# Attention and feed-forward kernel: the first two key groups in four shared chunk transfers

### What is the reference?

```python
# per sequence: x [128, 512], ctx [128, 512], mask [128, 128]; 32 heads of 128; all float32
def xattn(h, ctx, mask):
    h1 = rmsnorm(h) * ln_weight
    q, k, v = h1 @ w_q.T, ctx @ w_k.T, ctx @ w_v.T        # w_*: [4096, 512]
    score = q @ k.T + position_bias                       # per head, no scaling
    prob = where(mask, softmax(where(mask, score, -inf)), 0)
    return h + (prob @ v) @ w_out.T                       # w_out: [512, 4096]

def ffn(h):
    return (silu((h @ Wg.T) * ag) * ((h @ Wu.T) * au)) @ Wd.T * ad   # inner width 1376

x = x + xattn(layernorm(x), ctx, mask)
x = x + ffn(layernorm(x))
```

### What does the change do?

The columns that `ctx`, `k0`, `x` and `k1` fill become one tile `first`, filled by four transfers: `ctx` with chunk 0 of both `k0` and `k1`; chunk 1 of both; `x` and its small rows with chunk 2 of both; chunk 3 of both. TensorE multiplies `k0` and `k1` together, chunk by chunk, each into its own bank, and the 4 products between them are gone. `v0` and `q0` keep their place in the queue and come in two half transfers each, with a semaphore of their own for the first half. The first item that reuses a buffer and the second both wait for `k1`'s last product. The two fill lists are new.

```diff
-SECOND_PRODUCTS = 4
-FIRST_LOADS = 2
+PAIR = 2
+PAIR_WIDTH = PAIR * D
+CTX_AT = 0
+PAIR_AT = [DC * S, DC * S + PAIR_WIDTH, DC * S + 2 * PAIR_WIDTH + XW, DC * S + 3 * PAIR_WIDTH + XW]
+X_AT = DC * S + 2 * PAIR_WIDTH
+FIRST = DC * S + XW + DC * PAIR_WIDTH
+BEGIN = [range(CTX_AT, PAIR_AT[1]), range(PAIR_AT[1], X_AT), range(X_AT, PAIR_AT[3]), range(PAIR_AT[3], FIRST)]
+WITH_CTX, WITH_X = 0, 2
+HALVED = [("v", 0), ("q", 0)]
-HI_FILL = [0, 0, 0, 2, 2, 0, 3, 0, 1, 0, 2, 2, 0, 1, 1, 1, 1, 0, 2, 0, 2, 2, 2, 0, 0, 2, 0, 2, 2, 2, 0, 1, 1, 0, 2,
-           2, 0, 2, 0, 0, 3, 0, 1, 3, 0, 2, 1, 0, 2, 0, 2, 1, 1, 2, 2, 4, 4, 2, 2, 4, 0, 0]
-LO_FILL = [0, 0, 0, 2, 2, 4, 2, 2, 0, 4, 2, 4, 2, 2, 4, 0, 1, 3, 5, 1, 2, 2, 2, 5, 1, 2, 1, 1, 1, 2, 3, 2, 1, 2, 2,
-           1, 2, 3, 0, 1]
+HI_FILL = [0, 0, 0, 1, 3, 1, 1, 0, 2, 0, 2, 2, 0, 1, 1, 1, 1, 0, 2, 0, 2, 1, 1, 2, 0, 2, 1, 1, 0, 4, 0, 0, 3, 1, 0,
+           0, 1, 1, 2, 2, 1, 1, 0, 3, 0, 2, 1, 0, 2, 0, 2, 1, 2, 1, 2, 5, 3, 3, 0, 0, 5, 0]
+LO_FILL = [0, 0, 0, 2, 2, 4, 2, 2, 0, 4, 4, 2, 2, 3, 1, 2, 2, 2, 3, 0, 5, 2, 2, 4, 2, 2, 0, 2, 1, 2, 2, 4, 1, 2, 2,
+           0, 0, 1, 0, 5]
...
-        raw = [sb(f"raw{i}", [P, DC * D]) for i in range(RAW)]
+        first = sb("first", [P, FIRST])
+        raw = [first[:, PAIR_AT[c]:PAIR_AT[c] + DC * D] for c in range(0, DC, DC // PAIR)]
+        raw += [sb(f"raw{i}", [P, DC * D]) for i in range(PAIR, RAW)]
...
             def load(i):
                 item = ITEMS[i]
                 if i >= RAW:
-                    before = ITEMS[i - RAW]
+                    before = ITEMS[max(i - RAW, PAIR - 1)]
...
+                if item in HALVED:
+                    half = slice(0, width // 2), slice(width // 2, width)
+                    sp.dma_start(raw[i % RAW][:, half[0]], source(item)[:, half[0]]).then_inc(half_in[item], 16)
+                    sp.dma_start(raw[i % RAW][:, half[1]], source(item)[:, half[1]]).then_inc(w_in[i % RAW], 16)
                     return
...
-            sp.dma_start(ctx_raw[:, :, :], ctxt).then_inc(ctx_in, 16)
-            load(0)
-            sp.dma_start(x_row[:, :], x).then_inc(x_in, 16)
-            for i in range(1, len(ITEMS)):
+            for part, source_of in enumerate([begin, pairs[0], begin_x, pairs[1]]):
+                cols = BEGIN[part]
+                sp.dma_start(first[:, cols.start:cols.stop], source_of).then_inc(begin_in[part], 16)
+            for i in range(PAIR, len(ITEMS)):
...
+            def first_pair():
+                for c in range(DC):
+                    pe.wait_ge(begin_in[c], 16)
+                    for n in range(PAIR):
+                        dst = TURNED_BANK[ITEMS[n]]
+                        for h in range(HG):
+                            start = PAIR_AT[c] + n * D + h * DH
+                            mm = pe.matmul(dst[:, h * S:(h + 1) * S], first[:, start:start + DH], ctx_raw[:, c, :],
+                                           start=c == 0 and h == 0, stop=c == DC - 1 and h == HG - 1, skip_group_check=True)
+                        if c == DC - 1:
+                            mm.then_inc(item_done, 1)
...
-                if (kind, n) == ITEMS[1]:
-                    keep_running(SECOND_PRODUCTS)
```

More of the change, by code:

```diff
@@ L92, in rows_of @@
     return LAST_ROWS if item[0] == "d" and FB[item[1]][0] + chunk == FC - 1 else P
-def loads(item):
-    return FIRST_LOADS if item == ITEMS[0] else 1
 def pieces(item):
@@ L113, in made_by, with program @@
     return QUEUE.index((item, piece)) + 1
-HI_FILL = [0, 0, 0, 2, 2, 0, 3, 0, 1, 0, 2, 2, 0, 1, 1, 1, 1, 0, 2, 0, 2, 2, 2, 0, 0, 2, 0, 2, 2, 2, 0, 1, 1, 0, 2,
-           2, 0, 2, 0, 0, 3, 0, 1, 3, 0, 2, 1, 0, 2, 0, 2, 1, 1, 2, 2, 4, 4, 2, 2, 4, 0, 0]
-LO_FILL = [0, 0, 0, 2, 2, 4, 2, 2, 0, 4, 2, 4, 2, 2, 4, 0, 1, 3, 5, 1, 2, 2, 2, 5, 1, 2, 1, 1, 1, 2, 3, 2, 1, 2, 2,
-           1, 2, 3, 0, 1]
-def program(nc, x, ctxt, bias, w_begin, wq, wk, wv, wo, wgu, wgu_last, wd, wd_last, wd_end, ag, ad, out):
+HI_FILL = [0, 0, 0, 1, 3, 1, 1, 0, 2, 0, 2, 2, 0, 1, 1, 1, 1, 0, 2, 0, 2, 1, 1, 2, 0, 2, 1, 1, 0, 4, 0, 0, 3, 1, 0,
+           0, 1, 1, 2, 2, 1, 1, 0, 3, 0, 2, 1, 0, 2, 0, 2, 1, 2, 1, 2, 5, 3, 3, 0, 0, 5, 0]
+LO_FILL = [0, 0, 0, 2, 2, 4, 2, 2, 0, 4, 4, 2, 2, 3, 1, 2, 2, 2, 3, 0, 5, 2, 2, 4, 2, 2, 0, 2, 1, 2, 2, 4, 1, 2, 2,
+           0, 0, 1, 0, 5]
+def program(nc, begin, begin_x, bias, pairs, wq, wk, wv, wo, wgu, wgu_last, wd, wd_last, wd_end, ag, ad, out):
     f32 = mybir.dt.float32
@@ L154, in program @@
         hT = [cT, at[0], cT]
-        ctx_raw = sb("ctx_raw", [P, DC, S])
-        x_row = sb("x_row", [P, XW])
+        ctx_raw = first[:, CTX_AT:DC * S].rearrange("p (c n) -> p c n", n=S)
+        x_row = first[:, X_AT:X_AT + XW]
         x_sb = x_row[:, 0:D]
@@ L200, in program @@
         LAST_DOWN = [(S_BANK, range(0, LAST)), (PT_BANK, range(LAST, D))]
-        begin_in = [sem(f"begin_in{n}") for n in range(FIRST_LOADS)]
+        begin_in = [sem(f"begin_in{n}") for n in range(DC)]
+        half_in = {item: sem(f"{item[0]}{item[1]}_half_in") for item in HALVED}
         w_in = [sem(f"w_in{i}") for i in range(RAW)]
-        x_in, ctx_in, ag_in, ad_in = (sem(n) for n in ("x_in", "ctx_in", "ag_in", "ad_in"))
+        ag_in, ad_in = (sem(n) for n in ("ag_in", "ad_in"))
         bias_in = [sem(f"bias_in{i}") for i in range(BIAS)]
@@ L264, in loaded @@
         def loaded(i):
-            return 16 * len(range(i, 0, -RAW)) + (16 if i == len(ITEMS) - 1 else 0)
+            return 16 * len(range(i, PAIR - 1, -RAW)) + (16 if i == len(ITEMS) - 1 else 0)
         @block.sync
@@ L276, in source @@
                     return wd[n] if n < len(FB) - 1 else wd_last
-                return wo[n] if kind == "o" else {"q": wq, "k": wk, "v": wv}[kind][n - (kind == "k")]
+                return wo[n] if kind == "o" else {"q": wq, "k": wk, "v": wv}[kind][n - PAIR * (kind == "k")]
             def load(i):
@@ L286, in load @@
                         sp.wait_ge(lo_ready, made_by(before, len(pieces(before)) - 1))
[L287 to L290, removed]
+                width = chunk_width(item) * chunks_of(item)
+                if item in HALVED:
+                    half = slice(0, width // 2), slice(width // 2, width)
+                    sp.dma_start(raw[i % RAW][:, half[0]], source(item)[:, half[0]]).then_inc(half_in[item], 16)
+                    sp.dma_start(raw[i % RAW][:, half[1]], source(item)[:, half[1]]).then_inc(w_in[i % RAW], 16)
                     return
-                width = chunk_width(item) * chunks_of(item)
                 if item == ("d", len(FB) - 1):
@@ L432, in take_values @@
                     act.activation(flat(at[g % VALUES][0], heads), columns(source, heads), ACT.Copy).then_inc(at_hi, 1)
-            act.wait_ge(ctx_in, 16)
+            act.wait_ge(begin_in[WITH_CTX], 16)
             act.activation(cT[0][:, :, :], ctx_raw[:, :, :], ACT.Copy).then_inc(ctx_hi, 1)
@@ L454, in _ @@
                         act.wait_ge(x_turned, 1)
-                        act.wait_ge(x_in, 16)
+                        act.wait_ge(begin_in[WITH_X], 16)
                         for c in range(DC):
@@ L585, in _ @@
             dve.tensor_tensor(cT[1][:, :, :], ctx_raw[:, :, :], cT[0][:, :, :], ALU.subtract).then_inc(ctx_lo, 1)
-            dve.wait_ge(x_in, 16)
+            dve.wait_ge(begin_in[WITH_X], 16)
             dve.bn_stats(stats[:, :], x_sb).then_inc(stats_set, 1)
@@ L771, in project @@
                 item = (kind, g)
+                if item in ITEMS[0:PAIR]:
+                    if item == ITEMS[0]:
+                        first_pair()
+                    return
                 if item in TURNED:
@@ L779, in project @@
                 if item in WHOLE:
-                    pe.wait_ge(ctx_in, 16)
+                    pe.wait_ge(begin_in[WITH_CTX], 16)
                     for c in range(DC):
                         if c == 0:
+                            pe.wait_ge(half_in[item], 16)
+                        if c == DC // 2:
                             pe.wait_ge(w_in[INDEX[item] % RAW], loaded(INDEX[item]))
@@ L791, in project @@
                 parted_products(item, dst, xT if kind == "q" else cT)
+            def first_pair():
[9 more added lines that the diff above has]
+                            mm.then_inc(item_done, 1)
             def turned_products(item):
-                kind, g = item
                 dst = TURNED_BANK[item]
[L797 to L800, removed]
+                pe.wait_ge(x_whole, 1)
                 for c in range(DC):
[L802 to L806, removed]
+                    if c == 0:
+                        pe.wait_ge(half_in[item], 16)
+                    if c == DC // 2:
                         pe.wait_ge(w_in[INDEX[item] % RAW], loaded(INDEX[item]))
                     for h in range(HG):
-                        mm = pe.matmul(dst[:, h * S:(h + 1) * S], chunk_of(raw, item, c, range(h * DH, (h + 1) * DH)), moving,
```

(12 more changed lines are left out.)

### What did one profiled run look like?

One profiled execution on the slowest core, in us unless ns is written; L12 is line 12 of the kernel. 1 busy time (PEld: TensorE's weight loads), 2 busy tenths in 40 slices (PEclk: granted clock), 3 DMA queues, 4 the chain that ended last, 5 costly groups with the idle time before them and its releaser, 6 DMA issues.

```text
span 157.3 us, 2285 instructions; the slowest of 8 cores (156.0 to 157.3 us)
## 1 busy us (share of the span) xinstructions
PE 150.6 (96%) x817; PEld 128.6 (82%) x817; DVE 126.9 (81%) x154; ACT 118.3 (75%) x214; POOL 18.6 (12%) x24
## 2 busy tenths in 40 slices
PE   6499999999999999999999999999999999999993
PEld 6399959888888888888888888898887877889872
DVE  0121047998998999996989997999997899999993
ACT  3101037999899999995899998999999849977620
POOL 1014005003300050030501100003000005100000
PEclk9999999999999999999999999999999999999999
DMA  6899999999999999999999999999999999997001
GB/s 99 238 291 296 342 336 345 325 339 343 308 365 323 354 325 340 314 319 347 363 306 315 335 323 362 344 296 350 329 346 309 304 307 316 343 222 200 14 0 67
DMA packets 8185, 46.01 MB, mean 292 GB/s; under 512 B 912, under 2 KB 1168, under 8 KB 3440
## 3 DMA queue, kind: packets, MB, share of 16 engines
q1 hardware_dynamic: 8176, 45.89, 91.1%
HBM read 45.62 MB, written 0.26 MB: 292 GB/s over the span
## 4 chain that ended last, share of the span: by engine, by line
PE 79%; DVE 8%; ACT 6%; DMA 4%; issue 1%; SPq 0%; ACTq 0%
PE bank L723 52%; PE bank L809 9%; DVE w_lo L533 5%; PE bank L894 4%; DMA raw<-in_w_begin 4%; PE bank L884 3%; PE bank L916 3%; ACT w_hi L378 2%; PE bank L784 2%; PE bank L903 2%; PE bank L845 2%; PE bank L931 1%; ACT nrm L414 1%; DVE negmax L553 1%; ACT pr L414 1%
## 5 line engine op out<-in xcount | busy, mean ns | idle before, releaser
L533 DVE TENSOR_TENSOR w_lo<-raw,w_hi 128x1024 fp32r<-128x1024 f32 (+1 forms) x68 | 81.8, 1240 | 6.9 <-ACT w_hi L378 6.7
L378 ACT ACTIVATE w_hi<-raw 128x1024 fp32r<-128x1024 f32 (+1 forms) x68 | 67.3, 1039 | 0.6 <-DMA raw<-in_wq 0.4
L723 PE MATMUL bank<-w_hi,cT_hi 128*128 128x512 f32 x56 | 22.9, 409 | 0.0
L343 POOL TENSOR_TENSOR bias<-bias,maskadd 128x512 f32<-128x512 f32 x8 | 13.3, 1664 | 80.5 <-DMA bias<-in_bias 80.5
L723 PE MATMUL bank<-w_hi,cT_lo 128*128 128x512 f32 x56 | 22.0, 392 | 0.0
L723 PE MATMUL bank<-w_hi,xT_hi 128*128 128x512 f32 (+1 forms) x52 | 20.5, 394 | 0.0
L723 PE MATMUL bank<-w_hi,xT_lo 128*128 128x512 f32 (+1 forms) x52 | 19.3, 381 | 0.0
L723 PE MATMUL bank<-w_lo,cT_hi 128*128 128x512 f32 x56 | 15.2, 391 | 0.0
L723 PE MATMUL bank<-w_hi,at_hi 128*128 128x512 f32 x36 | 14.7, 408 | 0.2 <-ACT at_hi L432 0.2
L723 PE MATMUL bank<-w_lo,xT_hi 128*128 128x512 f32 (+1 forms) x52 | 14.1, 380 | 0.0
L723 PE MATMUL bank<-w_lo,at_hi 128*128 128x512 f32 x36 | 13.8, 396 | 0.0
(11 more groups left out here) (94 smaller groups left out, 219.4 us busy)
## 6 DMA issues: line engine op xcount, KB each, us to landing
raw<-in_wv SPq DMA_DIRECT2D x8, 1024.0 KB, 21.3
raw<-in_wq SPq DMA_DIRECT2D x8, 1024.0 KB, 22.1
raw<-in_wo SPq DMA_DIRECT2D x8, 1024.0 KB, 22.3
raw<-in_wk SPq DMA_DIRECT2D x7, 1024.0 KB, 22.5
raw<-in_wgu SPq DMA_DIRECT2D x4, 1024.0 KB, 21.4
bias<-in_bias SPq DMA_DIRECT2D x8, 256.0 KB, 22.8
raw<-in_wd SPq DMA_DIRECT2D x2, 1024.0 KB, 20.6
raw<-in_wgu_last SPq DMA_DIRECT2D x2, 704.0 KB, 22.1
```

Source lines behind the costliest of these rows:

```text
L343: pool.tensor_tensor(bm[g % BIAS][:, :, :], bm[g % BIAS][:, :, :], maskadd[:, :, :].broadcast_to([P, HG, S]), ALU.add).then_inc(bm_ready, 1)
L378: act.activation(part_of(w_hi, item, piece), part_of(raw, item, piece), ACT.Copy, scale=scale)\
L533: dve.tensor_tensor(part_of(w_lo, item, piece), part_of(raw, item, piece), part_of(w_hi, item, piece), ALU.subtract).then_inc(lo_ready, 1)
L723: return pe.matmul(dst, stationary[part][0:rows, c, :], chunk_of(ring, item, c, cols), start=first, stop=last)
```

### How fast was the old version?

| | |
|---|---|
| device time, median of 3 runs | 159.07 us (158.6 to 159.19) |
| the profiled execution | 160.29 us |
| its span, first to last instruction, slowest core | 157.3 us |
| spans of the 8 cores | 156.0 to 157.3 us |
| TensorE busy | 150.6 us (96%) |
| VectorE busy | 126.9 us (81%) |
| ScalarE busy | 118.3 us (75%) |
| chain of waits, TensorE's share | 79% |
| chain of waits, DMA's share | 4%, all `raw<-in_w_begin` |
| DMA | 46.01 MB, mean 292 GB/s |

### Did it help?

Change in run time: +0.57%.

| | before | changed |
|---|---|---|
| device time, median of 20 runs each | 159.25 us | 160.01 us |
| ratio to the kernel before | | 1.0057 (95% interval 1.0034 to 1.0080) |
| the same again, beside three of the experiments | | 1.0048 (1.0005 to 1.0092) |
| profiled execution, its span | 160.29, 157.3 us | 159.54, 157.7 us |
| spans of the 8 cores in it | 156.0 to 157.3, mean 156.8 | 155.5 to 157.7, mean 156.7 |

The change makes the kernel slower by 0.57%, where I forecast 0.74% faster (157.9 us from 159.07). The two profiled executions alone do not show the loss; the timed runs do: the profiled execution of the kernel before is one of its longer ones, that of the changed kernel one of its shorter ones.

What follows compares the result with a forecast made beforehand. The prediction took TensorE to bound the kernel: 159.07 us, less 0.9 for the filler products and 0.2 for the earlier start, plus 0.1 for v1's unmoved split, gives 157.9 us, range 157.0 to 159.1.

Steps and rivals of the forecast that it cites:

- what is taken off TensorE's work near the start should therefore reach the end: Start of the kernel: TensorE, busy 99.56 of 100 us later, passes early savings to the end if weights and splits keep up.
- the term for weights that land no earlier: At v1's split, starting at 23.55 us as its transfer lands and not moving with TensorE: 0.1 us of the gain lost.
- halving v0 and q0 should give nothing: Transfers of v0 and q0: cutting each in halves gains nothing, since TensorE did not wait for them.
- The filler products are worth 0.9 us: Between k0 and k1: removing the 4 filler products (8 records) on TensorE saves about 0.9 us.
- The same slow and fast halves of the products: The 64 records of k0 and k1: first 32 still take 6.75 us, next 32 still 3.74 us, in the new order.
- An earlier start by 0.2 us: TensorE's first wait: 768 KB in one transfer instead of two starts it 0.2 to 0.5 us earlier, counted as 0.2.
- x comes 1.7 us later and is not waited for: x lands behind another 512 KB, about 1.7 us; normalised near 14.3 us, well before TensorE turns it near 17.9.
- The way to slower that I named: Splits paced by transfers and new fill lists: TensorE waits for w_lo, some 1.8 us in all, giving 159.9; chance of slower 0.10.

### Why was the prediction wrong?

I predicted 157.9 us, 0.74% faster than 159.07, and 160.01 against 159.25 us was measured, a ratio of 1.0057 (1.0034 to 1.0080). The step that failed is the first: "what is taken off TensorE's work near the start should therefore reach the end". In the sum it is the term for weights that land no earlier, which I put at 0.1 us: about 1.5 of the 1.8 us gained went there by 32 us. A smaller step failed with it: "halving v0 and q0 should give nothing".

**The main cause of the measured outcome.** The start did become faster, by more than I said, and all of it was given back, since the next thing that TensorE needs does not come earlier: the transfers of `v1` and `q1`, the first weights that are split. ScalarE began to split `v1` at 23.51 us, and at 23.55 before the change. On top of that the halves of `v0` and `q0`, each of which reads 4 KB out of every 8 KB of memory, cost time, and that makes the kernel slower than it was. These numbers show the two parts:

- With the 1 MB transfer of `v0` taken out ahead of `v1` and `q1`, the changed kernel took 157.16 us, against 160.05 as it is. A part of that is what `v0`'s halves cost (next point); against 159.00 us without that cost, the 1 MB gave 1.84 us. The same edit moved the kernel before only from 159.20 to 158.58 us, which is within its interval. So the landing held up the changed kernel and hardly the one before.
- With `v0` and `q0` in one transfer each, read from two solid blocks of 512 KB, the kernel took 159.00 us, against 160.05 for the changed kernel and 159.20 for the kernel before in the same set of runs. So the halves as they are, two transfers that each read every other 4 KB, cost about 1 us, and the rest of the change gained next to nothing there.
- With `v0` and `q0` whole again, as in the kernel before, the ratio was 0.9954 (0.9929 to 0.9979) and not 1.0057. This was another set of runs, in which the kernel before took 160.23 us and not 159.2. By the ratios the halves cost 1.0% and the rest of the change gains 0.5%; by the plain times, 159.53 and 160.09 us, the halves cost 0.35%.
- With the halves kept as two transfers, but each read from one solid block, the ratio was 0.9978 (0.9948 to 1.0009), again in another set (160.04 us, the kernel before 160.34). By the ratio most of the cost is how the halves lie in memory, by the plain time none of it. The DMA rate follows the memory alone; for the time it is not settled.

**TensorE bounds the kernel, so its savings arrive: wrong here.** The reading rested on TensorE being busy 99.56 of 100 us between 40 and 140 us. That is true, and it nearly holds after the change (99.10 us). But whether a saving at 8 to 19 us gets there depends on 24 to 33 us, and there TensorE was only just fed: ScalarE already waited 0.22 us for `v1`'s transfer before the change, and 1.07 us in the mean of the 8 cores. I had the row of the one core and took 0.1 us off for it. When the first user already waits, there is no slack: of 1.65 us by which TensorE reached `q0` earlier (mean of 8 cores), 0.26 were left at the transposes of group 0's probabilities and 0.08 at the end of the span.

**The filler products are worth 0.9 us: mis-sized.** With them alone removed the kernel before had a ratio of 0.9978 (0.9946 to 1.0011), and TensorE reached `q0` only 0.2 us earlier, since `k1` was in one transfer and not there yet (3.48 us of idle time on core 1). The fillers stood in a wait on 6 of the 8 cores.

**The same slow and fast halves of the products: mis-sized, to the good.** The 64 products of `k0` and `k1` took 9.04 us in one run on core 0 where they had taken 6.75 and 3.74. In the mean of the cores TensorE stood 1.79 us ahead behind them, not 1.1. Multiplying both items chunk by chunk as they land fits this: `k1` was in at 13.3 us before and its 32 products (3.74 us) could only follow, while the last chunk of both was in at 13.0 us and only 16 products hung on it. No run tested that alone.

**An earlier start by 0.2 us: right in kind, and larger.** One transfer of 768 KB in place of two let TensorE start at 6.25 us and not at 6.68 (mean of 8 cores).

**x comes 1.7 us later and is not waited for: right but for the size.** VectorE's statistics of x started at 11.22 us and not at 10.09, 1.1 us later, and TensorE did not wait for the normalised x.

**Halving gives nothing: wrong.** I asked only whether TensorE waited for `v0` and `q0`, and not what the halves do to the queue. The queue moved 223 GB/s between 12 and 14 us (mean of 8 cores), and 313 in the kernel before. The Trainium skill, Perfetto Trace Analysis, section DMA Optimizations, advises splitting transfers "if DMA engines are generally idle"; here their busy share was about 1.0 from 10 us on, and splitting did not pay, which agrees.

**The way to slower that I named came near in its number, in part by luck.** I gave 159.9 us, from TensorE waiting several times for `w_lo`, the VectorE half of the splits, paced by the transfers and by the new fill lists. TensorE's waits behind 24 us on the slowest core rose from 0.4 to 2.8 us, and the transfers pace them. But on that core none of them was for `w_lo` (one of 0.6 us was on the slowest core of a repeat of the changed kernel): the largest were 0.9 us for `w_hi` and 0.8 us for `qT`, both of ScalarE. The cost of the halves, which was not in that sum, is in the 160.01 us. And the new lists are not to blame: with the old ones in the changed kernel the ratio was 1.0171 (1.0118 to 1.0224), because ScalarE then splits both pieces of the late `v1` ahead of a copy that TensorE's next scores wait for. I had that way as a rare case, where ScalarE's wait for `v1` made a full absorption of the gain the likely one.

**What stays open.** The queue catches up with the dip by 22 us, and `q1` landed at much the same mean time in the profiled executions (27.5 us, and 27.2 before). So how the halves cost about 1 us in the timed runs stays open; that the dip is the way is not shown. What is shown is that cores whose `q1` lands later end later (correlation 0.87 and 0.98 over the 8 cores in two executions of the changed kernel, 0.69 in one of the kernel before), and that the spans of the cores lie further apart with the halves: standard deviation 0.90 and 0.82 us, against 0.56 before, 0.61 with whole transfers and 0.53 with one transfer each out of solid halves. The spread is the smaller part of the loss: in a repeat of the changed kernel the mean core was 0.94 us longer than in the kernel before, and the slowest core's distance from the mean was larger by 0.33 us. Why the kernel before took 159.2 us in two sets of runs and 160.2 to 160.3 in two others is open too.

### What carries over to other kernels?

Before crediting a saving on the busiest engine, look for the next thing it takes that it does not set itself, here a weight transfer, and read how long its first user waited for it: any waiting there, here 0.2 us on one core and 1.1 in the mean, means no slack, however busy the engine is later. When a transfer is cut in pieces so that work can start sooner, lay each piece out as one block in memory (314 GB/s here against 223 in the same 2 us), and look at what the cut does to the queue. Time the kernel to compare with in the same set of runs: here it moved by 1 us between sets, more than the effect that was looked for. An order of work that is tuned to one arrival pattern, as the split lists here, has to be moved together with it.

### What did the runs show of the hardware?

- Reading 4 KB out of every 8 KB was slow in one stretch, and neither the packet size nor the number of transfers was the reason. In the window from 12 to 14 us, in the mean of 8 cores, halves read that way moved at 223 and 217 GB/s in two executions, at 259 in a third (with the old fill lists; 190 to 397 on single cores) and at 212 with half of `v0` left out; the same 4 KB packets out of solid 512 KB halves moved at 318 in one transfer and 314 in two, and whole 8 KB rows at 319. The DMA engines' busy share was about 1.0 in all of them. The Trainium skill, DMA: Bandwidth & Descriptors, section Latency and other measured facts, tells of a loss by row pitch in copies between HBM tensors, from pitches of 512 KiB up. Here the pitch is 8 KB, and whole rows of the same pitch lost nothing; whether the two losses have one cause no run shows.
- Behind the slow stretch the queue ran faster than its usual rate: 413 and 390 GB/s between 18 and 22 us, where the steady rate was about 330. The halves of `q0`, read in the same way, landed at 19.0 and 20.3 us, so not every such transfer was slow.
- The granted clock of TensorE fell to 0.50, which is 1.2 GHz, for about 3 us early in some cores and not in others: in the changed kernel on cores 0 and 6, between about 8.3 and 11.7 us; an idle stretch of about 2 us had ended at 7.1 and 7.3 us. On other cores the same records ran at half the rate while the granted clock read 1.00, as the 32 products of `k0` in the kernel before did on core 0 (6.75 us, and 3.74 for the next 32). The windows rows of the kernel before for cores 0, 3 and 1 show it: 12 records in 2 us at a reading of 1.00, 12 at 0.50, 20 at 1.00. So the reading of 1.00 this early does not say that the engine ran at the full rate.

```profile
10.00:12.00 2.00, 2.00 (x12) 2.00 (x10) 0.88 (x2) 0.00 (x0) 0.74 (x2) 1.00 0.95 311
...
10.00:12.00 2.00, 2.00 (x12) 2.00 (x11) 0.88 (x2) 0.00 (x0) 0.46 (x2) 0.50 0.96 324
...
10.00:12.00 2.00, 2.00 (x20) 2.00 (x19) 0.93 (x3) 0.19 (x1) 0.98 (x4) 1.00 0.91 287
```
